# Layer 1's expert rows in blocks of 512 and 256, and three of eight read-outs of the delta rule on GpSimd

**Profiler page.** How to read it: one execution, slowest core, us unless ns; L and a number is a source line. 1 busy time by engine, 2 the same in 40 slices (tenths; PEclk the granted TensorE clock), 3 DMA queues, 4 the chain that set the end, 5 groups by cost and what they waited for, 6 DMA issues and landing times.

```text
span 1756.2 us, 33624 instructions
## 1 busy us (share of the span) xinstructions
PE 1569.5 (89%) x12352; PEld 1098.2 (63%) x12354; DVE 1373.4 (78%) x2383; ACT 952.1 (54%) x1562; POOL 933.1 (53%) x974
## 2 busy tenths in 40 slices
PE   4889998998889998999899999999999998989950
PEld 3754455555556554545446887788888877778830
DVE  4879667776888688676768898788889898989842
ACT  4632566666666665557544456566555555545610
POOL 5236838753864464788775166511222366743156
PEclk9889999998999999899999999999999999999985
DMA  8974789988998576575447677665566677577413
GB/s 250 306 187 120 209 222 320 283 266 223 316 288 256 165 197 154 160 180 153 125 121 250 201 209 222 183 207 178 172 210 179 200 234 226 193 209 231 120 59 91
DMA packets 277380, 354.40 MB, mean 202 GB/s; under 512 B 32208, under 2 KB 203728, under 8 KB 271840
## 3 DMA queue, kind: packets, MB, share of 16 engines
q1 hardware_dynamic: 237024, 287.65, 56.9%
q0 software_dynamic: 17056, 33.66, 6.7%
q10 hardware_dynamic: 23136, 30.94, 5.2%
HBM read 197.48 MB, written 122.68 MB: 182 GB/s over the span
## 4 chain that ended last, share of the span: by engine, by line
PE 45%; DVE 16%; POOL 11%; DMA 9%; issue 8%; SPq 7%; ACT 4%; ACTq 0%; POOLq 0%; DVEq 0%
PE Y L1129 8%; PE R L872 6%; PE R L873 6%; PE R L874 6%; POOL gat L1413 5%; PE R L905 3%; POOL xs_dram L1439 3%; PE R L888 3%; DVE row_max L2003 3%; DMA q_rows<-kq 2%; POOL o_acc L1459 2%; PE Y L1023 2%; SPq L1311 1%; ACT probs L1611 1%; DVE gat L1824 1%
## 5 line engine op out<-in xcount | busy, mean ns | idle before, releaser
L1439 POOL DMA_INDIRECT xs_dram<-sc_in,pos x256 | 268.0, 1047 | 132.4 <-issue 67.9
L1413 POOL DMA_INDIRECT gat<-ys_dram,pos x256 | 270.8, 1058 | 109.0 <-issue 62.4
L1459 POOL TENSOR_TENSOR o_acc<-o_acc,read 128x512 f32<-128x512 f32 x112 | 146.1, 1304 | 289.4 <-DVE read L2110 288.1
L2003 DVE TENSOR_REDUCE row_max<-R 128x6 f32<-128x768 f32 x256 | 239.5, 953 | 59.2 <-PE R L986 55.8
L1129 PEld LDWEIGHTS Y<-fd,hid 128*128 128x128 f32 (+1 forms) x1824 | 233.0, 191 | 51.6 <-DVE hid L2148 24.8
L1129 PE MATMUL Y<-fd,hid 128*128 128x128 f32 (+1 forms) x1824 | 248.1, 279 | 13.5 <-DVE hid L2148 13.1
L1450 POOL TENSOR_SCALAR_AFFINE_SELECT probs<-probs 128x512 f32<-128x512 f32 x256 | 175.4, 686 | 158.9 <-ACT probs L1611 155.4
L1611 ACT ACTIVATE probs<-R 128x768 f32<-128x768 f32 x256 | 203.0, 809 | 94.5 <-PE R L1010 82.6
L905 PE MATMUL R<-ident_b 128*128 128x512 bf16 x860 | 233.3, 390 | 11.2 <-DVE hid L1997 2.7
L872 PE MATMUL R<-fhl,fw 128*128 128x512 f32 x418 | 184.5, 441 | 0.7 <-DVE fhl L2138 0.7
L1731 ACT ACTIVATE sil<-R 128x512 f32<-128x512 f32 x190 | 113.0, 596 | 132.4 <-PE R L874 104.4
(11 more groups left out here) (267 smaller groups left out, 3386.8 us busy)
## 6 DMA issues: line engine op xcount, KB each, us to landing
fw<-wf SPq DMA_DIRECT2D x38, 1408.0 KB, 7.4
q_rows<-kq SPq DMA_DIRECT2D x128, 256.0 KB, 5.2
fx<-xs_dram SPq DMA_DIRECT2D x86, 256.0 KB, 3.2
xs_dram<-gat SPq DMA_DIRECT2D x24, 512.0 KB, 5.6
qk_dram<-qk_parts SPq DMA_DIRECT2D x32, 384.0 KB
Q<-qk_dram SPq DMA_DIRECT2D x64, 192.0 KB
K<-qk_dram SPq DMA_DIRECT2D x64, 192.0 KB
fw<-wf SPq DMA_DIRECT2D x96, 128.0 KB
```

What stands on the lines that cost most here:

```text
L1413: pool.indirect_dma_start(gat[:, i % 2, 2 * t + a, :], None, ys_dram[l][g], bass.IndirectOffsetOnAxis(ap=pos[l][g][a][:, col:col + 1], axi ...
L1439: pool.indirect_dma_start(xs_dram[g], bass.IndirectOffsetOnAxis(ap=pos[l][g][a][:, col:col + 1], axis=0), sc_in[:, n % 2, t * P:(t + 1) * ...
L1459: pool.tensor_tensor(o_acc[:, :], o_acc[:, :], read[:, j % 2, :], ALU.add)\
L2003: dve.tensor_reduce(row_max[:, b, :, :, h2].rearrange("p c g -> p g c"), pair[:, :].rearrange("p (g c t) -> p g c t", g=2, t=P)[:, :, 0:3, :],
```

**Starting point.**

| what | value |
|---|---|
| time, median of 3 | 1749.11 us |
| the profiled execution: its own time, span | 1757.91 us, 1756.2 us |
| PE, DVE, ACT, POOL busy | 1569.5 (89%), 1373.4 (78%), 952.1 (54%), 933.1 us (53%) |
| granted TensorE clock, mean | 0.959 of full speed |
| hid product of a block (L2148) | x228, mean 686 ns |
| fw load (SP queue) | x38, 1408 KB each, 7.4 us to land |

**Task.**

```python
# delta rule, per head of 8x8 state, 16 heads
state = state * (1.0 - b * k[:, None] * k[None, :]) + b * (v[:, None] * k[None, :])
out_t[i] = sum_j state[i, j] * q[j]
# experts of layer 1 (E = 8, the last 4 masked; H = 704, K = 2)
h = silu(xf @ w1[e]) * (xf @ w3[e])
out = sum over the token's two experts of cw[e] * (h @ w2[e])
```

**Patch.** Two things. First, layer 1's experts: each expert's rows go into as many 512-row blocks as fit, and the rest into 256-row blocks; there are 17 wide and 9 narrow blocks in the first group, 9 and 9 in the second. A few small VectorE operations are added to the routing. Second, in chunks 0 to 13 GpSimd makes the read-out product of columns 1, 3 and 5, and adds it; there are two state buffers, so a scan waits for the read-out two columns back. Priorities of the scheduler are renumbered, so the stages' order on every engine shifts a little.

```diff
+READS_ON_POOL, READS_UNTIL = (1, 3, 5), 14
+FULL1 = [-(-(2 * c * C - E1 * (C - 1)) // C) for c in CHUNKS[1]]
+HALF1 = [(2 * c * C - f * C + E1 * (S - 1)) // S for c, f in zip(CHUNKS[1], FULL1)]
+def blocks_of(full, half):
+    wide = [((i + 0.5) / full, i * C, C) for i in range(full)]
+    narrow = [((i + 0.5) / half, full * C + i * S, S) for i in range(half)]
+    return [(row, size) for _, row, size in sorted(wide + narrow)]
+def pool_reads(n, j):
+    return n < READS_UNTIL and j in READS_ON_POOL
...
-                    moving = halves(fhl1[:, par, :, :])
+                    moving = halves(fhl1[:, par, :, 0:size_of(n)])
...
-                            three(bank[:, :], (hi, lo), moving).then_inc(bank.full, 1)
+                            three(bank[:, 0:size_of(n)], (hi, lo), moving).then_inc(bank.full, 1)
...
-                    for t in range(TILES):
+                    for t in range(size_of(n) // P):
                         ins = pe.matmul(y[:, t * P:(t + 1) * P], hid1[at, (FC1 * n + k) % 3, t * P:(t + 1) * P],
...
-        state = sb("state", [P, C])
+        state = [sb("state", [P, C]), nc.alloc_sbuf_tensor_at("state_odd", [P, C], F32, offset=state_at)]
...
                 if kind == "DS":
                     j = k
-                    pool.wait_ge(*read_made(n, j + 1))
+                    if pool_reads(n, j):
+                        pool.wait_ge(scanned, reads_until(n, j + 1)[1])
...
+                        pool.tensor_tensor(read[:, j % 2, :], q_rows[:, j, :], state[j % 2][:, :], ALU.mult)\
+                            .then_inc(pool_read, 1)
...
-                    if k + n > 0:
-                        wait(read_made.sem, HD * n + k)
-                    link(dve.tensor_tensor_scan(state[:, :], dw[:, k % 2, 0, :], dw[:, k % 2, 1, :], 0.0,
-                                                ALU.mult, ALU.add))
+                    if HD * n + k >= 2:
+                        for done, count in zip((read_made, pool_read), reads_until(*divmod(HD * n + k - 1, HD))):
+                            if count:
+                                wait(done, count)
+                    scan = dve.tensor_tensor_scan(state[k % 2][:, :], dw[:, k % 2, 0, :], dw[:, k % 2, 1, :], 0.0,
+                                                  ALU.mult, ALU.add)
+                    if pool_reads(n, k):
+                        scan.then_inc(scanned, 1)
+                        wait(scanned, reads_until(n, k + 1)[1])
+                        continue
...
-            t = max(f1[sum(NT[1][:g + 1]) - 1] + 76.5, d[n] + 56, t + 10)
+            t = max(f1[sum(NT[1][:g + 1]) - 1] + 76.50, d[n] + 60.18, t + 10)
```

More of the change, by code:

```diff
@@ L36 @@
 LAST = [[sum(c[:g + 1]) - 1 for g in range(NG)] for c in CHUNKS]
-NT = [[-(-((2 * c * C + EXPERTS[l] * (BLOCK[l] - 1)) // BLOCK[l] * BLOCK[l]) // C) for c in CHUNKS[l]] for l in range(2)]
-NB = [[t * C // BLOCK[l] for t in NT[l]] for l in range(2)]
-XS_ROWS = [max(NT[l][g] * C for l in range(2)) for g in range(NG)]
+FULL1 = [-(-(2 * c * C - E1 * (C - 1)) // C) for c in CHUNKS[1]]
[4 more added lines that the diff above has]
+    return [(row, size) for _, row, size in sorted(wide + narrow)]
+BLOCKS1 = [blocks_of(FULL1[g], HALF1[g]) for g in range(NG)]
+NT = [[-(-((2 * c * C + E0 * (BLOCK[0] - 1)) // BLOCK[0] * BLOCK[0]) // C) for c in CHUNKS[0]], [len(b) for b in BLOCKS1]]
+NB = [[t * C // BLOCK[0] for t in NT[0]], NT[1]]
+ROWS = [[t * C for t in NT[0]], [FULL1[g] * C + HALF1[g] * S for g in range(NG)]]
+XS_ROWS = [max(ROWS[l][g] for l in range(2)) for g in range(NG)]
 MAX_GT = max(max(c) for c in CHUNKS) * TILES
@@ L42, with reads_until @@
 MAX_NB = max(max(b) for b in NB)
+def pool_reads(n, j):
+    return n < READS_UNTIL and j in READS_ON_POOL
+def reads_until(n, k):
+    on_pool = sum(pool_reads(m, j) for m in range(n + 1) for j in range(HD if m < n else k))
+    return HD * n + k - on_pool, on_pool
 def group(l, n):
@@ L55, in tile_of, with size_of @@
     return g, f - g * NT[l][0]
+def size_of(f):
+    g, i = tile_of(1, f)
+    return BLOCKS1[g][i][1]
 W0_Q, W0_K, W0_M, W0_SG, W0_SU, W0_V, W0_R = (P * n for n in range(7))
@@ L316, in hw @@
     def hw(j):
-        return tb + (20.9 * j if j < fast else 20.9 * fast + 21.5 * (j - fast))
-    f0_start = a_time(7) + 126 - 4.6
-    f0 = [f0_start + 8.8 * f - 100.2 * (f >= NT[0][0]) for f in range(sum(NT[0]))]
+        return tb + (20.90 * j if j < fast else 20.9 * fast + 21.53 * (j - fast))
+    f0_start = a_time(7) + 121.40
+    f0 = [f0_start + 8.80 * f - 94.99 * (f >= NT[0][0]) for f in range(sum(NT[0]))]
     def experts0():
@@ L431, in table @@
     for g in range(NG):
-        t = max(b_end + 3.1, c_end[g] + 130.6, (f1[-1] if f1 else 0) + 16)
-        f1 += [t + 13.3 * f for f in range(NT[1][g])]
+        t = max(b_end + 18.33, c_end[g] + 130.60, (f1[-1] if f1 else 0) + 11.38)
+        for _, size in BLOCKS1[g]:
+            f1.append(t)
+            t += 13.30 * size / C
     def experts1():
@@ L444, in experts1 @@
             stage(t - 14, "LF1", f, after=after + [("RC4", 1, g, "DVE")], SP=2.8)
-            stage(t - 2, "FT1", f, after=[(("LF1", f, 0, "SP"), 8.0)], PE=0.43, ACT=(whole, since(f, 2, ("FC1", FC1 - 1, "PE"))),
-                  DVE=odd)
+            share = size_of(f) / C
+            one, two = (whole, odd) if share == 1 else (WHOLE_HALF, ODD_HALF)
+            stage(t - 2, "FT1", f, after=[(("LF1", f, 0, "SP"), 8.0)], PE=0.43 * share,
+                  ACT=(one, since(f, 2, ("FC1", FC1 - 1, "PE"))), DVE=two)
             banks("FT1", f, 0, ("FT1", f, 0, "DVE"))
@@ L452, in experts1 @@
                 i = FC1 * f + k
-                stage(t + 2.2 * k, "FC1", f, k, after=[("FT1", f, 0, "DVE")], PE=1.4 if k < FC1 - 1 else 0.7,
-                      ACT=(whole, [("FC1", *turn(2), "DVE")] if i >= 2 else []),
-                      DVE=(odd, [("FW", *turn(3), "PE")] if i >= 3 else []))
+                stage(t + 2.2 * k * share, "FC1", f, k, after=[("FT1", f, 0, "DVE")],
+                      PE=(1.4 if k < FC1 - 1 else 0.7) * share,
+                      ACT=(one, [("FC1", *turn(2), "DVE")] if i >= 2 else []),
+                      DVE=(two, [("FW", *turn(3), "PE")] if i >= 3 else []))
                 if k < FC1 - 1:
@@ L625, in two_layer_kernel @@
     xs_dram = [dram(f"xs_dram{g}", (XS_ROWS[g], P)) for g in range(NG)]
-    ys_dram = [[dram(f"ys_dram{l}{g}", (NT[l][g] * C, P)) for g in range(NG)] for l in range(2)]
+    ys_dram = [[dram(f"ys_dram{l}{g}", (ROWS[l][g], P)) for g in range(NG)] for l in range(2)]
     wf0 = dram("wf0", (E0, P, W0E))
@@ L674, in two_layer_kernel @@
         rev = sb("rev", [P, E0])
-        block_at = [sb(f"block_at{l}", [1, max(NB[l])]) for l in range(2)]
+        block_at = [[sb(f"block_at{l}{g}", [1, NB[l][g]]) for g in range(NG)] for l in range(2)]
+        state_at = top[0]
         keep = [[sb(f"keep{l}{g}", [P, EXPERTS[l], CHUNKS[l][g] * TILES]) for g in range(NG)] for l in range(2)]
@@ L884, in halves, with turn @@
                 return hl[:, 0, :], hl[:, 1, :]
-            def turn(bank, src):
-                for t in range(TILES):
+            def turn(bank, src, count=TILES):
+                for t in range(count):
                     ins = pe.transpose(bank[:, t * P:(t + 1) * P], src(t), ident[:, :])
@@ L1108, in _ @@
                     bank = take("R", ("fT1", n))
-                    turn(bank, lambda t: fx1[:, n % F1_BUFS, t, :]).then_inc(bank.full, 1)
+                    turn(bank, lambda t: fx1[:, n % F1_BUFS, t, :], size_of(n) // P).then_inc(bank.full, 1)
                 if kind == "FC1":
@@ L1304, in _ @@
                     if n >= 1:
-                        sp.wait_ge(*read_made(n - 1, 4 * k + 4))
+                        for done, count in zip((read_made, pool_read), reads_until(n - 1, 4 * k + 4)):
+                            sp.wait_ge(done, count)
                     elif k == 0:
@@ L1722, in _ @@
                     wait(*bank.filled())
-                    act.activation(fhl1[:, par, 0, :], bank[:, :], ACT.Copy).then_inc(f_hi.sem, 1)
+                    to = slice(0, size_of(n))
+                    act.activation(fhl1[:, par, 0, to], bank[:, to], ACT.Copy).then_inc(f_hi.sem, 1)
                 if kind == "FC1":
-                    i = FC1 * n + k
+                    i, to = FC1 * n + k, slice(0, size_of(n))
                     if i >= 2:
@@ L1740, in _ @@
                         wait(*f1_saved(n - 2))
-                    act.activation(fz1[:, par, :, :].rearrange("p t d -> p (t d)"), bank[:, :], ACT.Copy)\
-                       .then_inc(bank.free, 1)
                     g, f = tile_of(1, n)
+                    row, size = BLOCKS1[g][f]
+                    rows = fz1[:, par, 0:size // P, :].rearrange("p t d -> p (t d)")
+                    act.activation(rows, bank[:, 0:size], ACT.Copy).then_inc(bank.free, 1)
                     wait(*bank.released())
```

(56 more changed lines are left out.)

62 lines of the change are left out of this document (40 added, 22 removed).

**Outcome.** Run time went up by 1.1%.

The kernel takes 1769.92 us after the change (median of 10 runs, 1762.28 to 1777.19) against 1750.97 us before (10 runs): a ratio of 1.011, 95% interval 1.0088 to 1.0132. It is slower by 19 us, where 1722 us was forecast with 0.08 for slower.

The account below looks back on a forecast made before the run. The prediction took nearly full TensorE and VectorE as the bound, both relieved by the change. Of about 30 us freed on both it counted 27 at the end, giving 1722 us, range 1698 to 1743.

Parts of the forecast that it names:

- TensorE saves about 34 us: Layer 1's expert blocks: 38 blocks at 551 us become 26 wide and 18 narrow ones at 517 us of TensorE time.
- VectorE saves near 29 us: 42 read-outs leaving VectorE save 30 us, block products some 5; scans slowed beside GpSimd add 6 back.
- GpSimd gains 55 us where it has room: The 42 read-out products moved to GpSimd add 42 x 1.3 = 55 us there, where it was taken to have room.
- The path: Delta rule in layer 1: moving read-outs off VectorE was taken to shorten it; no separate size given.
- 27 us at the end: Whole kernel: of about 30 us freed on both engines, 27 count; the rest goes to block joints and six more weight loads.
- The slower side: Whole kernel: chance 0.08 of being slower by over 0.5%, with one way to it named.
- The case named: GpSimd read-outs queue behind scatters and gathers, scans wait for state buffers; delta rule slips 2 to 3 us per chunk, about 1765 us.

**Why the prediction was wrong.**

**The main cause.** The forecast took TensorE's and VectorE's load as what bounds layer 1. What sets its pace is the delta rule's chain from chunk to chunk through four engines that each keep a fixed order. From the start of chunk 2 to that of chunk 15 it took 692 us before and 722 after, while TensorE's real work was 632 and 627 us and VectorE was busy for 606 us in both: the load stayed and the waiting grew. GpSimd's last gathers stand in its order behind or between the adds of chunk 15, so chunk 15, which started 31 us later, also held up the end. Where the expert blocks of the changed kernel were spaced wider, 21 us of TensorE work left that stretch, and it shrank by 7 us; with 38 us out it shrank by 17. Less TensorE work mostly becomes waiting.

The new blocks do most of the stretching. With them and no product on GpSimd, the 13 steps took 722 us in the old order and 728 in the new one, against 692 and 701 with the old blocks. The products on GpSimd alone made it 710.

**Where the time went.** In the profiled executions (1756.2 and 1770.1 us) the first expert block ended 27.6 us later (5.0 of them were there before the delta rule began), the stretch of the blocks was 29.7 us shorter, and the part from the last block to the end 16.0 us longer: 13.9 us in sum, of a measured 19 in the medians.

**"TensorE saves about 34 us": right.** The 0.13 us of an FW piece was read high (the 1.05 us of eight hold the end of the last one; from start to start it is 0.11), which hardly moves the saving. The step of a 256-column matmul was forecast as 0.13 us. The timeline after shows 0.12:

```profile
1199.48 0.28 PE L911 MATMUL R<-fhl,fw 128*128 128x256 f32 x1
1199.60 0.28 PE L912 MATMUL R<-fhl,fw 128*128 128x256 f32 x1
...
1199.72 0.28 PE L910 MATMUL R<-fhl,fw 128*128 128x256 f32 x1
```

Counted by matmuls times their median steps, the blocks' FC1 and FW took 492 us of TensorE before and 455 after, 37 less. That the stretch of the blocks fell by a like amount (716.1 to 686.4 us) is in part luck, as it also began later: with the new blocks alone it fell by 16.

**"VectorE saves near 29 us": wrong in size.** It gave up 9.7 us (1373.4 to 1363.7). The 42 products gone are 30 us, but those left, first products included, took 70.9 us where all had taken 92.0: a saving of 21, since read-outs into `read` from the even state buffer slowed to 899 ns. The scans cost 7.2 us more, as forecast (6), and the block products gave 4. The last 8 us weren't in the sum: 4.1 are small constants for the block numbers, set at 58 to 62 us, and 3.6 the weighting of the gathered rows. The slowing is seen in two rows of the kernel before, a GpSimd add and the scan that starts under it:

```profile
1202.88 1.29 POOL L1459 TENSOR_TENSOR o_acc<-o_acc,read 128x512 f32<-128x512 f32 x1 [3.43 <-DVE read L2110]
...
1203.32 1.93 DVE L2100 TENSOR_TENSOR_SCAN state<-dw 128x512 f32<-128x512 f32 x1
```

The scan took 1.93 us instead of 1.22; it had 0.85 us of the add still beside it. In the kernel after, 85 scans with none of GpSimd's products or adds beside them had a median of 1.217 us, and 24 with over half a microsecond beside them averaged 2.10. Products whose input comes from PSUM, as `dw` and `hid`, show no such cost (a mean of 1.22 us for `dw`, beside GpSimd or not). The Trainium skill, "SBUF — State Buffer", section "Who interferes with whom", says that a VectorE instruction with two SBUF inputs contends with a GpSimd instruction that reads SBUF. The trace agrees, for scans and read-outs alike (12 read-outs with over half a microsecond of GpSimd beside them averaged 1.59 us instead of 0.69).

**"GpSimd gains 55 us where it has room": the size right, the room wrong.** The 42 products took 54.3 us, and its busy time rose by 74 us (933.1 to 1007.1). The average over the kernel (53%) hid that GpSimd was busy for 79.68 of 100 us from 850 to 950 us, in one line with the scatters that layer 1's first block waits for. From the delta rule's first scan to the end of that block it took 124.8 us before and 147.4 after. With the order kept and the products back on VectorE it was 144.6, planned without them 133.7, and with the renumbering alone 132.4. So the start is late by the new order, and by the room that it keeps for the products, more than by the products themselves: their 3 us are inside the spread of 4 to 5 us between executions.

**The path: wrong.** A read-out moved off VectorE was taken to shorten the delta rule. With the products on GpSimd alone, in the old order and the old blocks, the kernel took 1779.46 us, 30 us more. A chunk's eight columns took 30.8 us, not less than 30.9, so the products weren't what spaces them; and in the old order, where GpSimd also scatters or gathers, `o_acc` came late and TensorE waited 20.9 us for it, 2.5 before. In the changed kernel, planned for the products, that wait was 1.8 us, and a chunk's columns took 31.1 us; there the added time lies between a chunk's last scan and the next one's first, 23.2 us instead of 21.3. With the old order and old blocks, the quiet chunks 6 to 10 showed no loss (196 against 198 us).

**"27 us at the end": the step that failed.** It assumed that about 30 us freed on the two busiest engines come off the end but for 3, and put the delta rule's step and the new order of the stages at nothing. The step grew from 53.2 to 55.5 us a chunk instead. The experts ended at 1679.1 us, the delta rule's chunk 15 began at 1681 (1650 before), and dummies stood where expert work had been. The last group's gathers then shared GpSimd with chunk 15's adds. In the six kernels where seven of GpSimd's adds came behind the last block, the last part took 91 to 103 us; in the five where none did, 72 to 75.

**The slower side.** The case named, a delta rule pushed back by 2 to 3 us per chunk and an end near 1765 us, came out in its numbers: 55.5 us per chunk against 53.2, and 1769.92 us. Its mechanism, scans waiting for state buffers, wasn't what did it, so the agreement is luck: VectorE stood before its scans for 6.0 us in those 13 steps, where it had stood for 5.3, and with every product back on VectorE the steps still took 723 us and the kernel 1763.65.

**What stays open.** Parts tried alone cost 30 us (read-outs), 26 (blocks), 21 (the scheduler's numbers), and together 19, so they don't add. The numbers change no work at all, only the order. That shows that the engines' fixed order is worth some 20 us here, and that the order before suited its kernel better than these others; which waits in it do so wasn't settled, nor why the narrower blocks lengthen the waits between the chunks. TensorE's granted clock isn't the cause: with the products back on VectorE it was 1.00 in those 13 steps instead of 0.98, and they took as long. Whether some order of the new blocks would keep their 30 us wasn't shown either: two wider spacings were slower.

**What to carry to other kernels.**

Where in-order engines are interleaved by a fixed plan, two engines at 90% don't prove that their load is the bound: take the steps of the recurrent chain from the trace (here one chunk every 53 us) and ask which term of that step the change shortens. Before work moves to an engine that is half idle on average, look at the stretches in which its own queue sets a start or an end. And try each part alone, and the reordering alone: here pure reordering cost 21 us, as much as either real part, so a gain that is computed from work and comes to no more than that can be lost to the order alone.

**What was not expected of the hardware.**

A half-width matmul with its own weight load steps at 0.12 us, half of 0.23 for 512 columns, so 256-row blocks cost TensorE nearly nothing in width. A scan or SBUF product of VectorE that meets a GpSimd tensor operation waits for most of what is left of it (1.22 to 1.93 us with 0.85 us left), while products that read PSUM are not slowed. Taking out 40 us of dummy matmuls lowered the mean granted clock only to 0.932 to 0.943 of full speed in its runs, from 0.952 to 0.962, and the kernel took 1772.35 us against 1769.92.
